# Placing the edge records of a graph network: turned one-hots built from loaded lane rows, records copied by ScalarE

**Trace summary.** One profiled execution on the slowest core, in us unless ns is written; L12 is line 12 of the kernel. 1 busy time (PEld: TensorE's weight loads), 2 busy tenths in 40 slices (PEclk: granted clock), 3 DMA queues, 4 the chain that ended last, 5 costly groups with the idle time before them and its releaser, 6 DMA issues. The chain is left out here.

```text
span 6088.9 us, 83104 instructions
## 1 busy us (share of the span) xinstructions
PE 2932.3 (48%) x21843; PEld 2577.2 (42%) x21844; DVE 2394.3 (39%) x6222; ACT 759.7 (12%) x1621; POOL 3873.6 (64%) x4105
## 2 busy tenths in 40 slices
PE   6434444432222232213566666666364666666666
PEld 4333333321222222213555555555333656655654
DVE  6555555541222232257333333333244333333334
ACT  0111110100000000001111111111021212211212
POOL 0678778875666666633888888888503555565551
PEclk9665656665655566656877777778656888888888
DMA  2200000003222222211434433443431222222222
GB/s 94 82 10 11 10 11 10 11 10 94 65 67 65 63 70 66 67 29 14 35 35 35 36 35 35 36 36 35 73 95 47 61 62 61 60 61 61 59 61 59
DMA packets 310857, 293.26 MB, mean 48 GB/s; under 512 B 61667, under 2 KB 251552, under 8 KB 309791
## 3 DMA queue, kind: packets, MB, share of 16 engines
q0 software_dynamic: 198144, 170.19, 18.0%
q1 hardware_dynamic: 109790, 109.45, 6.2%
q10 hardware_dynamic: 2880, 13.11, 0.5%
HBM read 198.61 MB, written 93.92 MB: 48 GB/s over the span
## 5 line engine op out<-in xcount | busy, mean ns | idle before, releaser
L1095 POOL DMA_INDIRECT sums_dram<-we_merged_rows,we_idx x832 | 1286.1, 1546 | 420.5 <-issue 204.9
L1727 POOL DMA_INDIRECT ed_bg<-b_rows_dram,ed_idx x832 | 799.4, 961 | 558.1 <-issue 283.8
L802 POOL DMA_INDIRECT sc_k<-k_rows_dram,sc_idx x832 | 798.5, 960 | 437.5 <-issue 245.6
L657 POOL DMA_INDIRECT records_dram<-rec_out,row_idx x784 | 784.3, 1000 | 205.8 <-issue 114.7
L888 PE MATMUL ps_q<-tab,sc_oht 128*128 x1664 | 311.6, 364 | 797.2 <-DVE sc_oht L817 411.3
L888 PEld LDWEIGHTS ps_q<-tab,sc_oht 128*128 128x128 f32 x1664 | 291.9, 272 | 812.7 <-issue 812.5
L1246 PE MATMUL ps_merged<-we_rows,we_same_dst 128*128 128x129 f32 x1664 | 335.8, 364 | 588.8 <-issue 439.3
L1761 DVE TENSOR_TENSOR vals<-vals,ps_ed_s 128x128 f32 x832 | 238.8, 287 | 837.9 <-PE ps_ed_s L1858 416.0
L1246 PEld LDWEIGHTS ps_merged<-we_rows,we_same_dst 128*128 128x128 f32 x1664 | 286.7, 259 | 624.1 <-issue 614.6
L1858 PE MATMUL ps_ed_s<-ed_ohf,ed_efs 128*128 128x128 f32 x1664 | 282.7, 323 | 350.5 <-ACT ed_efs L1804 317.2
L1148 DVE SCALAR_TENSOR_TENSOR we_firsts<-we_merged_rows,lane_unmark,two_marks 128x4 f32<-128x4 f32 x208 | 46.3, 223 | 1013.9 <-ACT we_merged_rows L1191 1013.9
(11 more groups left out here) (282 smaller groups left out, 6159.1 us busy)
## 6 DMA issues: line engine op xcount, KB each, us to landing
sc_lane_rows<-lanes_dram SPq DMA_DIRECT2D x104, 256.0 KB
ed_lane_rows<-lanes_dram SPq DMA_DIRECT2D x104, 256.0 KB
sc_k<-k_rows_dram,sc_idx POOLq DMA_INDIRECT x832
sums_dram<-we_merged_rows,we_idx POOLq DMA_INDIRECT x832
ed_bg<-b_rows_dram,ed_idx POOLq DMA_INDIRECT x832
sums_dram<-zero_rows ACTq DMA_DIRECT2D x20, 640.0 KB, 10.2
records_dram<-rec_out,row_idx POOLq DMA_INDIRECT x784
co_rows<-sums_dram SPq DMA_DIRECT2D x48, 256.0 KB, 4.0
```

Source lines behind the costliest of these rows:

```text
L657: pool.indirect_dma_start(c.rec_rows, bass.IndirectOffsetOnAxis(ap=idx[:, b, j:j + 1], axis=0), out[:, b, j, :], None, bounds_check=SLOTS ...
L802: pool.indirect_dma_start(kg[:, r, k * F:(k + 1) * F], None, c.k_dram[:, :], bass.IndirectOffsetOnAxis(ap=idx[:, r, k:k + 1], axis=0)).the ...
L1095: pool.indirect_dma_start(c.acc_dram[k][:, :], bass.IndirectOffsetOnAxis(ap=idx[:, r, k:k + 1], axis=0), rows[:, r, k, 0:F], None, compute ...
L1727: pool.indirect_dma_start(bg[:, r, k * F:(k + 1) * F], None, c.b_dram[:, :], bass.IndirectOffsetOnAxis(ap=idx[:, r, k:k + 1], axis=0)).the ...
```

**Old kernel.**

- time, median of 3 runs (lowest, highest): 6084.17 us (6077.27, 6087.65)
- the profiled execution's time, and its span: 6090.64 us, 6088.9 us
- busy over the span: TensorE, VectorE, ScalarE, GpSimd: 2932.3, 2394.3, 759.7, 3873.6 us
- scatters of placing (L657): count, start of first and last: 784, 183.4 us and 1393.9 us
- from 600 to 900 us: TensorE, VectorE, ScalarE, GpSimd busy: 126.36, 160.72, 32.71, 235.41 us
- from 600 to 900 us: granted TensorE clock, DMA share: 0.59, 0.05

**Reference program.**

```python
def _L0_gnn_ref(...):              # 8 heads of 16
    q, k, v = (node_features @ W.T + b for each of q, k, v)
    scores = jnp.sum(q[src] * k[dest], axis=-1) / jnp.sqrt(D) + attention_mask
    seg_max = jax.ops.segment_max(scores, src, num_segments=N)
    ex = jnp.exp(scores - seg_max[src])
    weights = ex / jax.ops.segment_sum(ex, src, num_segments=N)[src]
    out = jax.ops.segment_sum(v[src] * weights[:, :, None], dest, num_segments=N)
    return out.reshape(N, F) @ Wo.T + bo

def _L1_gnn_ref(...):
    edge_in = jnp.concatenate([x[row], x[col], edge_features], axis=-1)
    edge_feat = silu(silu(edge_in @ eW1 + eb1) @ eW2 + eb2)
    agg = jax.ops.segment_sum(edge_feat, row, num_segments=x.shape[0])
    return silu(jnp.concatenate([x, agg], axis=-1) @ nW1 + nb1) @ nW2 + nb2

x = _layernorm(x + _L0_gnn_ref(x, edge_index, edge_attr_8, ...))
x = _layernorm(x + _L1_gnn_ref(x, edge_attr_2, edge_index, ...))
```

**Patch.** While `count_nodes` runs, the lanes of all edges (`e.lane`) are transposed in 7 blocks, copied out of PSUM and stored to DRAM as rows (`edge_lanes_dram`). In placing, SyncE loads a group's 8 rows to all 128 partitions (256 KB for a group), and VectorE compares them with the partition's number: that gives the turned one-hots, with no transpose and no copy by ScalarE. ScalarE copies a group's records with one instruction, once the scatters of two groups before have landed, and it issues the loads of x and the stores of k that SyncE issued before. GpSimd waits for the copied records and the indices once per group and issues eight scatters in a row.

```diff
@@ -59,6 +59,7 @@
 PG = 8
 IT = ET // PG
 RF = NT // 16
+EB = -(-ET // P)
 
 
 class Ctx:
@@ -266,6 +267,7 @@
         nc, c.sems, "count_windows count_lanes counted base_step ends_turned tile_past tile_windows "
         "node_counts nodes_before")
     s_z, s_f, s_io, s_rec = semaphores(nc, c.sems, "zero_set float_masks tile_iota record_attrs")
+    s_lturn, s_lrow, s_lout = semaphores(nc, c.sems, "edge_lanes_turned edge_lane_rows edge_lanes_out")
     with ExitStack() as t:
         sb = lambda n, s, d: t.enter_context(nc.sbuf_tensor(n, s, d))
         ohl = sb("count_oh", [P, 2, P, PG], BF16)
@@ -287,6 +289,8 @@
         ps_n = t.enter_context(nc.psum_tensor("ps_nodes", [P, 512], F32))
         ps_e = t.enter_context(nc.psum_tensor("ps_ends", [P, 512], F32))
         ps_w = [t.enter_context(nc.psum_tensor(f"ps_win{n}", [P, 512], F32)) for n in range(2)]
+        ps_l = [t.enter_context(nc.psum_tensor(f"ps_edge_lanes{n}", [P, 1024], BF16)) for n in range(2)]
+        lrows = sb("edge_lane_rows", [P, EB, P], BF16)
         HT = NT // 2
         with nc.Block() as block:
             @block.sync
@@ -294,6 +298,11 @@
                 for j in range(NT // RF):
                     sp.dma_start(c.rec_dram[:, j * RF * R:(j + 1) * RF * R],
                                  c.rfill[:, :, :].rearrange("p t r -> p (t r)")).then_inc(c.s_rfill, 16)
+                for j in range(EB):
+                    t0, n = j * P, min(P, ET - j * P)
+                    sp.wait_ge(s_lrow, j + 1)
+                    sp.dma_start(c.edge_lanes_dram[t0:t0 + n, :], lrows[0:n, j, :]).then_inc(s_lout, 16)
+                sp.wait_ge(s_lout, 16 * EB)
 
             @block.gpsimd
             def _(pool):
@@ -308,6 +317,10 @@
             def _(act):
                 act.activation(onef[:, :], c.ones[:, :], ACT.Copy).then_inc(s_f, 1)
                 act.activation(trif[:, :], c.tri[:, :], ACT.Copy).then_inc(s_f, 1)
+                for j in range(EB):
+                    n = min(P, ET - j * P)
+                    act.wait_ge(s_lturn, j + 1)
+                    act.activation(lrows[0:n, j, :], ps_l[j % 2][0:n, 0:P], ACT.Copy).then_inc(s_lrow, 1)
                 act.wait_ge(e.s_in, 64)
                 act.activation(e.rec[:, :, 0:H], e.mask[:, :].rearrange("p (t h) -> p t h", h=H), ACT.Copy).then_inc(s_rec, 1)
                 act.activation(e.rec[:, :, C_ATTR:C_ATTR + 2], e.attr[:, :].rearrange("p (t h) -> p t h", h=2),
@@ -349,6 +362,10 @@
 
             @block.tensor
             def _(pe):
+                for j in range(EB):
+                    t0, n = j * P, min(P, ET - j * P)
+                    wait_count(pe, s_lrow, j - 1)
+                    pe.transpose(ps_l[j % 2][0:n, 0:P], e.lane[:, t0:t0 + n], c.identb[:, :]).then_inc(s_lturn, 1)
                 pe.wait_ge(s_z, 1)
                 pe.wait_ge(s_f, 2)
                 pe.matmul(ps_c[:, 0:WC], c.ones[:, :], zero[:, 0:WC], start=True, stop=False)
@@ -380,18 +397,20 @@
 
 
     nc = c.nc
-    names = ("place_onehot_n place_onehot_w place_turned place_onehot_t place_gram place_earlier place_table_kept "
+    names = ("place_onehot_n place_onehot_w place_onehot_t place_gram place_earlier place_table_kept "
              "place_counted place_slots masked slot slot_int slot_tile slot_scaled slot_lane slot_chunk slot_line row_index rec_slot")
-    (s_ohl, s_ohw, s_tr, s_lt, s_gram, s_gm, s_tab, s_hist, s_slots, s_msk, s_red, s_int, s_tile, s_mul, s_lane, s_chunk,
+    (s_ohl, s_ohw, s_lt, s_gram, s_gm, s_tab, s_hist, s_slots, s_msk, s_red, s_int, s_tile, s_mul, s_lane, s_chunk,
      s_line, s_idx, s_rec) = semaphores(nc, c.sems, names)
     s_sent = semaphores(nc, c.stack, "records_sent0 records_sent1")
-    (s_turn,) = semaphores(nc, c.sems, "scatter_turn")
+    s_lr = semaphores(nc, c.sems, "place_lanes_in0 place_lanes_in1")
+    s_turn, s_copy = semaphores(nc, c.sems, "scatter_turn record_copy_turn")
     (s_x, s_kout, s_w, s_bias, s_parts, s_mm, s_qv, s_k) = semaphores(
         nc, c.sems, "x_in k_out w_in qkv_bias place_parts qkv_ready qv_read k_read")
     with ExitStack() as t:
         sb = lambda n, s, d: t.enter_context(nc.sbuf_tensor(n, s, d))
         ohl = sb("place_oh", [P, 2, P, PG], BF16)
         ohw = sb("place_ohw", [P, 2, PG, WC], BF16)
+        lane_rows = sb("place_lane_rows", [P, 2, PG * P], BF16)
         lt = sb("place_oh_t", [P, 2, PG, P], BF16)
         kb = sb("place_table_parts", [P, 2, 2, PG, WC], BF16)
         gm = sb("place_earlier", [P, 2, PG, P], BF16)
@@ -412,7 +431,6 @@
         bk = sb("b_qkv_rows", [P, 3 * F], BF16)
         xt = sb("xt", [P, P], F32)
         kt = sb("k_rows", [P, F], F32)
-        pst = t.enter_context(nc.psum_tensor("ps_place_t", [P, PG * P], BF16))
         psg = t.enter_context(nc.psum_tensor("ps_gram", [P, PG * P], F32))
         pss = [t.enter_context(nc.psum_tensor(f"ps_slots{b}", [P, 512], F32)) for b in range(2)]
         pstab = t.enter_context(nc.psum_tensor("ps_table", [P, 512], F32))
@@ -425,20 +443,11 @@
                     sp.dma_start(w[:, j * F:(j + 1) * F], a[m]).then_inc(s_w, 16)
                     sp.dma_start(bias[:, j * F:(j + 1) * F], row_vector(a[v], F)).then_inc(s_w, 16)
 
-                def load(win, cols=P):
-                    wait_count(sp, s_mm, win)
-                    sp.dma_start(xt[:, 0:cols], a["xT"][:, bass.ds(win * P, cols)]).then_inc(s_x, 16)
-
-                def store(win):
-                    sp.wait_ge(s_k, win + 1)
-                    sp.dma_start(c.k_dram[bass.ds(win * P, P), :], kt[:, :]).then_inc(s_kout, 16)
-                load(0)
-                with sp.Fori(0, NW - 2) as i:
-                    load(i + 1)
-                    store(i)
-                load(NW - 1, LAST)
-                store(NW - 2)
-                store(NW - 1)
+                def lanes(i, b):
+                    g = 2 * i + b
+                    wait_count(sp, s_lt, g - 1)
+                    sp.dma_start(lane_rows[:, b, :], lanes_of(c.edge_lanes_dram, g * PG, PG)).then_inc(s_lr[b], 16)
+                each_pair(sp, lanes)
                 sp.wait_ge(s_kout, 16 * NW)
                 sp.wait_ge(c.s_azero, 16 * ACC * (AROWS // P // ZC))
 
@@ -448,6 +457,13 @@
                     g = 2 * i + b
                     wait_count(dve, s_hist, g - 1)
                     nodes_onehot(dve, c, e, g * PG, ohl[:, b]).then_inc(s_ohl, 1)
+
+                def turned(i, b):
+                    g = 2 * i + b
+                    dve.wait_ge(s_lr[b], 16 * i + 16)
+                    wait_count(dve, s_slots, g - 1)
+                    dve.tensor_scalar(lt[:, b].rearrange("p k n -> p (k n)"), lane_rows[:, b, :], c.pid[:, 0:1], None,
+                                      ALU.is_equal).then_inc(s_lt, 1)
 
                 def windows(i, b):
                     g = 2 * i + b
@@ -488,6 +504,7 @@
                     dve.wait_ge(s_msk, g + 1)
                     ahead, half, there = pair_at(i, b, 2)
                     if there:
+                        turned(ahead, half)
                         windows(ahead, half)
                     dve.tensor_reduce(slot[:, :], own[:, :, :], AX_X, ALU.add).then_inc(s_red, 1)
                     dve.wait_ge(s_red, g + 1)
@@ -516,6 +533,7 @@
                         if there:
                             work(at, half)
                     if isinstance(i, int) and i == -1:
+                        turned(0, b)
                         windows(0, b)
                     if isinstance(i, int) and i == -1 and b == 1:
                         bias_rows_of_qkv()
@@ -547,11 +565,14 @@
                     for j in range(AROWS // P // ZC):
                         act.dma_start(rows[:, j * ZC * F:(j + 1) * ZC * F], c.fill[:, :]).then_inc(c.s_azero, 16)
 
-                def turned(i, b):
+                def load(win, cols=P):
+                    act.dma_start(xt[:, 0:cols], a["xT"][:, bass.ds(win * P, cols)]).then_inc(s_x, 16)
+
+                def record(i, b):
                     g = 2 * i + b
-                    act.wait_ge(s_tr, g + 1)
-                    wait_count(act, s_slots, g - 1)
-                    act.activation(lt[:, b].rearrange("p k n -> p (k n)"), pst[:, :], ACT.Copy).then_inc(s_lt, 1)
+                    wait_count(act, s_sent[b], 16 * PG * i)
+                    act.sem_inc(s_copy, 1)
+                    act.activation(out[:, b, :, :], e.rec[:, bass.ds(g * PG, PG), :], ACT.Copy).then_inc(s_rec, 1)
 
                 def window(win):
                     act.wait_ge(s_mm, win + 1)
@@ -560,14 +581,21 @@
                     act.activation(c.vtab[:, cols], psx[:, 2 * F:3 * F], ACT.Copy).then_inc(s_qv, 1)
                     wait_count(act, s_kout, 16 * win)
                     act.activation(kt[:, :], psx[:, F:2 * F], ACT.Copy).then_inc(s_k, 1)
+                    if not (isinstance(win, int) and win == NW - 1):
+                        load(win + 1, LAST if isinstance(win, int) and win == NW - 2 else P)
+                    act.wait_ge(s_k, win + 1)
```

(49 more changed lines are left out.)

**Forecast.** GpSimd's instruction stream was taken to bound placing: 10.4 us of scatters and gaps plus stalls and landings make 11.1 us a group against 12.4, saving 125 us; less 8 us at the count's start, 6084 minus 117 is 5967 us, range 5925 to 6035.

**Effect.** New time over old: 1.0222, so slower.

The changed kernel takes 6218.44 us (median of 8 runs, 6214.03 to 6223.36) against 6083.21 us before (8 runs, 6074.41 to 6092.87): 1.0222 times, with a 95% interval of 1.0211 to 1.0233. It is slower by 135 us; the forecast was 5967 us.

The account below looks back on a forecast made before the run.

Parts of the forecast that it names:

- The pace of the row: Placing, scatters on GpSimd: without a copy between, the gap is 0.30 us, so the period falls from 1.35 to 1.28 us.
- The group's edge: Placing, between two groups' scatters on GpSimd: 2.05 us before; the larger part of the gain was expected here.
- The 7.3 us a group counted for VectorE's work: Placing, VectorE: 6.6 us a group busy plus about 0.7 us for one-hots, still fitting under 10.4 us.
- The stalls on the row index: Placing, GpSimd waiting for VectorE's row index: the old stalls add 0.35 us a group.
- TensorE off the path: Placing, TensorE: it loses transposes that were counted as off the path; no saving from them entered the sum.
- The allowance for landings: Placing: as much again as the 0.35 us of old stalls, for scatters that must land before two rings are reused.
- What the copies were worth: Placing, GpSimd's record copies: 1.9 us of a group's 12.4 us, to be taken over by ScalarE.
- VectorE and the one-hots: Placing, VectorE: the turned one-hots add about 0.7 us a group, twice 0.355 us for 512 columns.
- The transposes and stores ahead of the count: Start of the count: seven transposes, copies and stores of lane rows cost an estimated 8 us at most.
- The strongest way to the slower side: Placing: lane loads and ScalarE's waits stall 8 us in every fifth group more; about 6110 us; slower given 0.07.
- Later stages: After placing: untouched by the change, no time gained or lost.

**Why the prediction was wrong.**

The prediction took GpSimd's instruction stream as the limit of placing, counted 11.1 us a group after the change for 12.4 us before, and forecast 5967 us. The kernel takes 6218.44 us, because a group takes 13.8 us (600 us for 43.5 groups).

The main cause: scatters that GpSimd issues in a dense row, with no copy between them, hold TensorE's results back, so the next row index comes late and GpSimd stands idle. With a useless copy of 16 floats ahead of each scatter put into the changed kernel, it falls from 1.022 to 1.003 times before (6037.81 us against 6020.28 us on the same chip), and from 600 to 1200 us VectorE doesn't wait for TensorE any more. With waits and increments but no copies it takes 6208.2 us, against 6021.1 us for the kernel before.

Step by step:

- **The pace of the row: right.** The prediction put two scatters without a copy between them 1.28 us apart, and most are. The group's edge, 2.05 us before, is gone too: 16 scatters run through. The 7.3 us a group counted for VectorE's work fits as well: it is busy 7.0 us a group in the changed kernel (304.62 us for 43.5 groups), and with only one of a group's eight scatters issued placing took 7.3 us a group.
- **The stalls on the row index: this is the step that failed.** The prediction added 0.35 us a group for the old stalls and as much for landings, and called TensorE off the path. From 600 to 1200 us GpSimd issued 348 scatters, 43.5 groups, and was idle for 245.2 us, of which gaps of 0.30 us are 104 us; the other 141 us are 3.2 us a group, four and a half times the 0.7 us allowed. The old stalls were read as a constant. But the index waits for TensorE's results, and how late these are depends on GpSimd's own stream: VectorE's waits for them (`ps_gram` and `ps_slots`) went from 104.9 us to 221.5 us in 600 us, and to nothing with idle copies between the scatters. The allowance for landings was not what ran over: 19 of the 22 long waits end 0.8 us after a row index is written, and the last of ScalarE's copies, which wait for landings, is done about 5 us or more before.
- **What the copies were worth: their sign was wrong.** They were counted as 1.9 us a group to be saved. Taking them away cost more than it saved. In the old kernel, with one copy for the whole group and then the row, VectorE's waits for the slots were 133.9 us in 600 us where they were 86.9 us, and it took 1.011 times as long.
- **VectorE and the one-hots: right.** They were put at 0.7 us a group and measured 0.49 us. The transposes and stores ahead of the count cost nothing: the first scatter starts at 179.4 us where it started at 183.4 us.
- **The strongest way to the slower side: near in the length of a stall, wrong in how often and in cause.** The prediction named stalls of 8 us in every fifth group more, by the lane loads and ScalarE's added waits, for about 6110 us. The stalls are there, most of them about 7 us, but after about every second group, and the time is 108 us above even that. With the lane loads and ScalarE's waits for landings in place and idle copies on GpSimd they vanish. ScalarE waits 559.4 us of 600 for landings in the changed kernel and 562.0 us in the one with idle copies, which is slower than the kernel before by only 0.3%.
- **Later stages: right.** Outside placing the span is 4871.9 us for 4878.4 us.
- **A slip that changes nothing.** From 183.4 us to 1393.9 us with the last scatter's 1 us is 1,211.5 us, not 1,213 us; a group is 12.4 us either way.

That the matmuls looked finished in time hid the cause. The Trainium skill ("Perfetto Trace Analysis", Summary: the profiler window per engine type) says that a TensorE record ends at an estimated time; the trace agrees: slots recorded as done at 849.03 us released VectorE at 861.91 us.

What stays open: the 0.3% left with the copies back was not taken apart, and a kernel with only the first two of the 98 lane loads gave no result. The runs show that copies between the scatters free TensorE and a semaphore step doesn't, but not through what the row holds it back. It may be the copy, or the wider spacing that comes with it: with eight idle copies a scatter goes out every 1.51 us on average, with the semaphore steps they still follow after 1.28 us. A pause without a copy was not tried. Nor is it shown whether TensorE computes later or only its signals come late.

**What to carry to other kernels.**

Don't take small instructions from GpSimd to make a longer row of indirect DMAs without trying it: here the copies between scatters cost 1.9 us a group, and without them a group took 1.4 us more (13.8 us for 12.4 us), because TensorE's results came later. When an engine waits for TensorE, read its lateness from the start of the reader, not from the end of the matmul record, and treat a stall that is there already as something that the change may feed. Where a row can't be avoided, one idle copy of 0.2 us for every eight scatters gave 6078 us, where semaphore steps alone gave 6208 us on the same chip.

**What the runs showed that was not expected.**

- TensorE's results reached VectorE 7.7 and 12.9 us after the recorded end around a row of 16 scatters; the second came 2.2 us after the row had ended (858.71 + 0.97 = 859.68 us, `place_masked` at 861.91 us). ScalarE got its results 7.1 us after the recorded end. With one scatter a group, VectorE's waits for TensorE were at most 0.5 us.
- In such a stretch the last matmuls are recorded 0.7 us apart and more, where most of the same kind stand 0.04 to 0.12 us apart. The Trainium skill ("Advanced Engine Details and Errata", Engine Queue Depths) gives TensorE a queue of 64 instructions. The trace doesn't contradict that: in the stretch around 846 us the spread begins with the last of the group's 40 matmuls, after more than 64 of its 80 loads and matmuls. That the earlier ones were recorded while they only stood in line is a guess that no run tests.
- The score stage of the kernel before issues its gathers in a row too, and VectorE's instruction that needs TensorE's results there waits up to 22.5 us for a sender that the profile can't name (waits, 1500 to 2100 us). It needs the gathers' data as well, so that this is the same effect isn't shown, and copies were not tried there:

```profile
DVE sc_prods L832 <- remote: 355.6, 23, 22.5
```
